# A routed mixture of experts behind a grouped convolution: every chunk routed alone, and the queues' order rewritten around it

## The edit

Every chunk is a batch of its own, so `EARLY` becomes 4 (still chunk 4) and the small tiles hold four columns instead of eight. `rank(n - 2)` moves to the middle of period n, ahead of `rows_and_logits(n - 1)`. `half_rstd_t(n + 1)` stands between the second and the third transfer of `dispatch(n)`. The last chunk's dispatch stands ahead of all `pass_on`. `early_table` and its matmuls move into period 7. The routing of chunk 6 and rows of chunk 7 come ahead of the first tile. In a unit `transpose_h(u - 1)` and `h_cols(u - 1)` stand ahead of `gate_up(u, 1)` and `silu(u, 1)`. `full_table` is cut into two parts, at units 3 and 4. The first register load of each set of units is for one unit, then three at a time.

```diff
-BATCHES = [(0, 2), (2, 4), (4, 5), (5, 6), (6, 7), (7, 8)]
+BATCHES = [(n, n + 1) for n in range(CHUNKS)]
-EARLY = 2
+EARLY = 4
-BT = 2 * TT
+BT = TT
...
-                for first in range(lo, hi, 4):
+                for first, last in [(lo, lo + 1)] + [(f, min(f + 3, hi)) for f in range(lo + 1, hi, 3)]:
...
# TensorE, chunk stage
-                if n >= 1:
-                    if n == 1:
+                if n >= 2:
+                    if n == 2:
                         pe.wait_ge(upper_ready, 1)
                         pe.wait_ge(consts_ready, 1)
+                    rank(n - 2)
+                if n >= 1:
                     rows_and_logits(n - 1)
...
+                if n == CHUNKS - 1:
+                    pe.wait_ge(pad_even, CHUNKS)
+                    pe.wait_ge(pad_odd, CHUNKS)
+                    table(0, entry1, 2, T1)
                 conv(n, 1)
...
+            rows_and_logits(CHUNKS - 1)
+            rank(LAST - 1)
             pe.wait_ge(w_lo_ready, E)
             pe.wait_ge(down_loaded, 16)
             transpose_z(0)
-            rows_and_logits(CHUNKS - 1)
# TensorE, tile stage
-                if u < UNITS:
-                    gate_up(u, 1, at[u])
-                if u == 0:
-                    rank(LAST - 1)
                 if u == 2:
                     rank(LAST)
                 if 1 <= u <= UNITS:
                     if u == 1:
                         pe.wait_ge(slots_ready, LAST)
                     transpose_h(u - 1)
+                if u < UNITS:
+                    gate_up(u, 1, at[u])
# ScalarE, chunk stage: weigh(n - 2) behind pad_both(n + 1); then
+            weigh(LAST - 1)
+            copy_rows(CHUNKS - 1)
             z_heads(0)
# VectorE, chunk stage
+                if n == CHUNKS - 1:
+                    early_table()
                 residual(n, 0)
+                if n >= 2:
+                    slots(n - 2)
+                    write_weights(n - 2)
+                if n == CHUNKS - 1:
+                    early_row()
                 if n >= 1:
                     stats_t(n - 1)
+                    variance_t(n - 1)
+                    top_two(n - 1)
+                    if n == CHUNKS - 1:
+                        residual(n, 1)
+                    order_pair(n - 1)
+                    scale_gap(n - 1)
...
-                if n == 1 or n == 3:
+                if 1 <= n <= 2:
+                    stats_x(2 * n + 2)
+                    stats_x(2 * n + 3)
+                    variance_x(n + 2)
+            slots(LAST - 1)
             stats_t(CHUNKS - 1)
             variance_t(LAST)
+            write_weights(LAST - 1)
+            z_tails(0)
+            top_two(LAST)
# GpSimd
+            half_rstd_t(0)
+            rstd_x(3)
+            for n in range(CHUNKS - 1):
+                dispatch(n, 0, TT // 2)
+                half_rstd_t(n + 1)
+                dispatch(n, TT // 2, TT)
+                if n == 0:
+                    rstd_x(4)
+            dispatch(CHUNKS - 1, 0, TT)
             for u in range(U2):
-                if u == 2:
-                    dispatch(7)
```

More of the change, by code:

```diff
@@ L86, in metaformer_moe @@
         tile_id, tile_row = sb("tile_id", [P, 1]), sb("tile_row", [P, 1])
-        neghalf = sb("neghalf", [P, BT])
-        warm = sb("warm", [P, BT])
+        neghalf = sb("neghalf", [P, 2 * TT])
+        warm = sb("warm", [P, 2 * TT])
         bias, negbias = sb("bias", [P, CH]), sb("negbias", [P, CH])
@@ L273, in load_set @@
             def load_set(lo, hi, src, width, tab, row0, need0=None):
-                for first in range(lo, hi, 4):
+                for first, last in [(lo, lo + 1)] + [(f, min(f + 3, hi)) for f in range(lo + 1, hi, 3)]:
                     i = 2 * (first - lo)
-                    load_units(first, min(first + 4, hi), src, width, tab, row0 + i,
+                    load_units(first, last, src, width, tab, row0 + i,
                                None if need0 is None else need0 + i)
@@ L610, in _ @@
             for n in range(CHUNKS):
-                for b, (c0, c1) in enumerate(BATCHES):
-                    if n == c1 + 1:
-                        weigh(b)
                 if n + 1 < CHUNKS:
                     pad_both(n + 1)
+                if n >= 2:
+                    weigh(n - 2)
                 if n >= 1:
@@ L632, in _ @@
                     z_heads(u + 1)
+                if 1 <= u <= UNITS:
+                    h_cols(u - 1)
                 if u < UNITS:
                     silu(u, 1)
-                if 1 <= u <= UNITS:
-                    h_cols(u - 1)
                 if u == 1:
@@ L857, in full_table @@
                                                ).then_inc(table2_step, 1)
+            def full_table():
                 dve.wait_ge(table2_step, 7)
@@ L984, in _ @@
                     z_tails(u + 1)
-                if u == 0:
-                    slots(LAST - 1)
-                    write_weights(LAST - 1)
                 if u < UNITS:
@@ L990, in _ @@
                 if u == 0:
-                    top_two(LAST)
                     order_pair(LAST)
                     scale_gap(LAST)
+                if u == 1:
+                    early_used()
                 if u == 2:
@@ L996, in _ @@
                     write_weights(LAST)
-                    early_used()
                 if u == 3:
+                    full_counts()
+                if u == 4:
                     full_table()
@@ L1018, in half_rstd_t, with dispatch @@
                                         ).then_inc(rh_ready, 1)
[L1020 to L1026, removed]
+            def dispatch(n, first, last):
+                if first == 0:
+                    pool.wait_ge(slots_ready, n + 1)
+                    pool.wait_ge(w_ready, n + 1)
+                    pool.wait_ge(rstd_written, n + 1)
+                    pool.wait_ge(t_copied, n + 1)
+                for i in range(n * TT + first, n * TT + last):
                     nc.gpsimd.indirect_dma_start(
```

26 lines of the change are left out of this document (2 added, 24 removed).

## The program it belongs to

```python
x = x + relu(conv3x3_grouped(layernorm_c(x, 1e-6), kernel, groups=8) + bias)   # x: 16 x 16 x 16 x 128
t = x.reshape(4096, 128)
f = layernorm(t, 1e-5)
logits = f @ router_w.T                      # 8 experts
vals, idx = top_k(logits, 2); w = softmax(vals)
y = sum over the two experts e of a token: w_e * ((silu(f @ gate_e) * (f @ up_e)) @ down_e)   # 128 -> 256 -> 128
out = t + y
```

## Where the time went without the edit

| | |
|---|---|
| median of 3 runs | 274.74 us (274.47 to 276.05) |
| profiled execution | 275.38 us, its span 273.5 us |
| mean granted clock of TensorE | 0.886 |
| busy: PE, DVE, ACT, POOL | 78%, 44%, 41%, 46% of the span |
| chunk stage and tile stage | 0 to about 114 us, and from there |

### Its profile

How to read it: one execution, slowest core, us unless ns; L and a number is a source line. 1 busy time by engine, 2 the same in 40 slices (tenths; PEclk the granted TensorE clock), 3 DMA queues, 4 the chain that set the end, 5 groups by cost and what they waited for, 6 DMA issues and landing times.

```text
span 273.5 us, 4375 instructions
## 1 busy us (share of the span) xinstructions
PE 214.4 (78%) x1184; PEld 174.3 (64%) x1184; DVE 121.1 (44%) x418; ACT 111.0 (41%) x247; POOL 124.7 (46%) x141
## 2 busy tenths in 40 slices
PE   7699999818829390397873999999898999899710
PEld 7477888717728280375753777777777777777510
DVE  5254464701520907055762455555454545455400
ACT  2567565606030000133431555555554555455400
POOL 7130220780282435225574365555437655555650
PEclk9999999995775957557999799999999999999965
DMA  6997000010010000421179333445423435421100
GB/s 230 365 387 240 0 2 2 30 50 0 9 43 31 12 30 19 101 61 40 61 196 218 108 107 111 117 138 136 146 68 88 140 94 153 119 86 38 41 30 0
DMA packets 22262, 26.33 MB, mean 96 GB/s; under 512 B 4176, under 2 KB 16980, under 8 KB 22240
## 3 DMA queue, kind: packets, MB, share of 16 engines
q1 hardware_dynamic: 17888, 17.46, 21.9%
q0 software_dynamic: 4064, 8.60, 9.4%
q10 hardware_dynamic: 288, 0.01, 0.1%
HBM read 15.84 MB, written 11.41 MB: 100 GB/s over the span
## 4 chain that ended last, share of the span: by engine, by line
PE 67%; issue 9%; DVE 7%; POOL 6%; DMA 4%; ACT 1%; SPq 1%; POOLq 1%; DVEq 0%
PE ps_gu L341 13%; PE ps_y L435 12%; PE ps_gu L416 9%; PE ps_gu L418 6%; PE ps_gu L417 6%; PE ps_h L425 5%; PE ps_z L405 3%; POOL zsa L1027 3%; PE ps_gu L357 2%; PE ps_y L307 2%; DMA zt<-zsa 2%; PE ps_h L370 2%; DMA zsa<-zr 2%; PE ps_y L370 1%; POOL zsb L1036 1%
## 5 line engine op out<-in xcount | busy, mean ns | idle before, releaser
L1036 POOL DMA_INDIRECT zsb<-zt x38 | 37.0, 973 | 34.1 <-DVE zt L905 19.7
L341 PE MATMUL ps_gu<-pad,ckw 128*128 128x256 f32 x192 | 51.8, 427 | 0.0
L587 ACT ACTIVATE sg<-ps_gu,zt 128x256 f32<-128x256 f32 x76 | 36.1, 474 | 36.3 <-PE ps_gu L418 35.8
L1049 POOL DMA_INDIRECT out<-zt x38 | 36.9, 971 | 24.1 <-DVE zt L905 17.1
L435 PEld LDWEIGHTS ps_y<-wall,hT 128*128 128x128 f32 x304 | 38.3, 195 | 12.1 <-issue 11.3
L435 PE MATMUL ps_y<-wall,hT 128*128 x304 | 43.8, 288 | 2.4 <-ACT hT L594 1.5
L341 PEld LDWEIGHTS ps_gu<-pad,ckw 128*128 128x128 f32 x192 | 40.5, 216 | 7.8 <-issue 1.4
L416 PE MATMUL ps_gu<-wall,z_lo 128*128 x76 | 38.9, 512 | 7.6 <-issue 6.6
L905 DVE SCALAR_TENSOR_TENSOR zt<-ps_y,zt 128x128 f32<-128x128 f32 x76 | 23.1, 346 | 48.5 <-PE ps_y L435 48.5
L1027 POOL DMA_INDIRECT zsa<-zr x32 | 31.7, 989 | 24.3 <-DVE zr L788 15.6
L581 ACT CAST z_hi<-ps_z 128x256 fp32r<-128x256 f32 x38 | 14.2, 374 | 50.2 <-PE ps_z L405 50.2
(11 more groups left out here) (157 smaller groups left out, 229.6 us busy)
## 6 DMA issues: line engine op xcount, KB each, us to landing
zt<-zsb SPq DMA_DIRECT2D x38, 131.0 KB, 2.2
zt<-zsa SPq DMA_DIRECT2D x38, 67.0 KB, 2.0
xt<-x_rows SPq DMA_DIRECT2D x8, 256.0 KB, 7.9
ew<-gate_up_w SPq DMA_DIRECT2D x8, 256.0 KB, 7.5
xp<-x_pairs SPq DMA_DIRECT2D x8, 256.0 KB, 8.6
zsb<-nulls SPq DMA_DIRECT2D x8, 131.0 KB, 4.2
wall<-down_w SPq DMA_DIRECT2D x1, 1024.0 KB, 12.2
ckw<-conv_k SPq DMA_DIRECT2D x1, 768.0 KB, 6.9
```

The lines of the kernel that those rows point to most:

```text
L341: last = nc.tensor.matmul(dst, ckw[:, h * BANDS + k, :], pad[n % 2][:, h * IMG:(h + 1) * IMG, below:below + PAIRS, dx:dx + WW], start=k == ...
L587: nc.scalar.activation(sg[u % 2][:, s, :], ps_gu[u % 2][:, s * N:s * N + H], ACT.Silu, scale=zt[:, u % RING, s, RSTD:RSTD + 1]).then_inc(s ...
L1036: nc.gpsimd.indirect_dma_start(zsb, bass.IndirectOffsetOnAxis(row[:, SLOT_B:SLOT_B + 1].bitcast(U32), 0), row, None, bounds_check=last_row ...
L1049: nc.gpsimd.indirect_dma_start(out, bass.IndirectOffsetOnAxis(row[:, TOKEN:TOKEN + 1].bitcast(U32), 0), row[:, ACC:ACC + P], None, bounds_ ...
```

## Timing with the edit

Run time went down by 13.4%.

The changed kernel takes 238.51 us (median of 4 runs, 235.86 to 239.75) against 274.61 us before; the ratio is 0.866, 95% interval 0.856 to 0.876. The forecast was 240, range 231 to 250. A second set of six runs of the same kernel gave 238.11 us and a ratio of 0.855 (0.850 to 0.859). Its runs fall into two groups, 235.7 to 236.4 and 239.8 to 241.0; experiment 8 looks at what sets them apart. The profiled execution took 238.01 us, its span is 236.0.

The account below looks back on a forecast made before the run. The prediction took the middle stage to be bound by one loop through GpSimd's queue. Gains of 19.4, 13.4, 2.0 and 0 us cut the span from 273.5 to 238.7; execution 240.6, forecast 240, range 231 to 250.

Parts of the forecast that it names:

- one loop through GpSimd's queue: Middle stage, 62 to 130 us: TensorE waits 17.9 us for residuals, held by gap_n, which needs GpSimd's power behind eight transfers.
- The count of the period: Chunk stage: TensorE 7.17 us a period with a rank in each; VectorE's residuals by F+7.7, wanted at F+7.8.
- the chain from 91.34 to 95.03: VectorE from stats_t to gap_n in the old profile, 3.7 us, said to have four GpSimd instructions beside it.
- Part 1: Chunk stage, chunks alone, powers between transfers, ranks mid period: conv(7, 0) ends at 71.6 instead of 91.0, 19.4 us gained.
- I take full clock through them: Chunk stage: TensorE's clock assumed to stay up through waits of 0.5 and 2.1 us around VectorE's statistics of x.
- The rival that priced one fall at 3.9 us: Chunk stage: clock falls or loop is GpSimd's; one fall 3.9 us, two or longer periods 245 to 254; 22 in 100.
- The rule on the lock between VectorE and GpSimd: Chunk stage: powers beside top_two could cost up to 1.04 us a chunk, 6 us, about 246; 3 of 22.
- Part 2: From conv(7, 0)'s end to the first gate matmul at 84.0: 12.4 us instead of 25.8, 13.4 gained, VectorE the chain.
- Part 3: First gate matmul to unit 7, chunk 7's transfers first, tables split: 31.1 us instead of 33.1, 2.0 gained.
- Part 4: Tile units, transposes of h moved ahead of gate_up(u, 1): value 0, units stay 3.27 us apart, 123.6 us from unit 7.
- the bound of 0.1: Tile units, reordered transposes of h: at most 0.1 us a unit over 38 units either way, 4 us.
- The work is the same: Tile units: reason given for taking 0 from moving the transposes of h, with 0.5 us to spare.

Follow-up runs that it names:

- experiment 8: The changed kernel itself, unaltered, measured again as a control: 238.11 us, ratio 0.855, three runs at 235.7 to 236.4 and three at 239.8 to 241.0.
- Experiments 4: The changed kernel with rank(n - 2) moved from mid period back to the period's end, behind conv(n, 1): 271.22 us, ratio 0.990.
- 11: The kernel before with only the ranks moved to mid period, ahead of rows_and_logits(n - 1): 250.90 us, ratio 0.905.
- experiment 3: The changed kernel with the power half_rstd_t(n + 1) put behind all four transfers of chunk n instead of behind two: 250.57 us, ratio 0.915.
- 9: The kernel before with only the powers moved between transfers, batches and ranks as they were: 264.32 us, ratio 0.949.
- experiment 6: The changed kernel with chunk 7's transfers, dispatch(7), put back behind pass_on(1): 238.74 us, runs from 234.95 to 241.53, no ratio.
- Experiments 1: The changed kernel with gate_up(u, 1) and silu(u, 1) put back ahead of transpose_h(u - 1) and h_cols(u - 1): 241.72 us, ratio 0.880.
- 2: The kernel before with only the transposes of h and the copies h_cols moved ahead of gate_up(u, 1) and silu(u, 1): 270.57 us, ratio 0.985.

## Afterwards

### Why the prediction was right, and where it was only lucky

*The bound.* Right in part: there is a loop from transfers to power to residual to rows. But the prediction called the middle stage one loop through GpSimd's queue. Experiments 4 and 11 show that the place of the rank on TensorE was the greater part: it alone takes away 25 us, and giving it up costs 33 of 36. That loop goes from TensorE's rank to VectorE's `slots`, and from there down VectorE's own list to the residual that TensorE waits for; it needs no GpSimd. The list of waits of before pointed at it: VectorE waited 28.3 us for ranks, and 10.7 us at `gap_n`:

```profile
DVE place L768 <- PE ps_y L380: 15.4, 2, 8.3
DVE place L768 <- PE ps_h L380: 12.9, 3, 7.9
DVE gap_n L757 <- issue: 7.5, 1, 7.5
DVE gap_n L757 <- POOL rh L1017: 3.2, 1, 3.2
```

The power's place is some 12 us either way (3, 9). The count of the period had both in it, which is why the sum held. Two readings were off by one without weight: the page's row has nine slices at 9 ahead of the first 5, not ten, and beside the chain from 91.34 to 95.03 lay three GpSimd instructions, not four (one of them, at 92.38, a power beside `top_two`).

*Part 1.* The period was right (7.13 against 7.17), and the waits nearly (3.3 against 2.6 us). The step that failed is "I take full clock through them": in the profile the clock fell behind the wait of 2.28 us and conv(7, 0) ended at 75.7, 4.1 us late. Without the fall it ends at 72.1 (experiment 8), 0.5 from the count. The rival that priced one fall at 3.9 us had the mechanism, and nearly the size (3.2). Whether the clock falls differs from run to run, so that a forecast of one value for this step was luck either way.

*The rule on the lock between VectorE and GpSimd.* In the profile of after the powers of four columns take 1.01 to 1.10 us. GpSimd's transfers take 0.97 to 1.04, but for the first, 1.18, which took as long before. VectorE's steps of `top_two` beside the power at 66.81 take 0.15 to 0.19, like the others. The Trainium skill, SBUF — State Buffer, "Who interferes with whom", says that a VectorE instruction with two inputs in SBUF contends with a GpSimd instruction that reads SBUF. The prediction's estimate from it was up to another 1.04 us a chunk; no power here is more than 0.06 us above the 1.04 of before.

*Part 2.* 11.2 us against 12.4. The chain was VectorE's as written. It was 0.5 us ahead at the start (the residual ahead of the early table began at 75.16), and `top_two` up to the residual took 2.1 us instead of 2.4; the early table took 2.2 instead of 2.0. The wait before the last chunk's transposes was 1.72 us (some 2.5 forecast), and the load was hidden.

*Part 3.* 29.4 against 31.1. `base_i` was ready at 102.6 (101.8 forecast), the null tiles began at 103.9, unit 7 followed 13.8 us after `base_i`; down(1) waited 1.52 us (1.5). From the first gate matmul to `base_i` it took 15.7 us where the count had 17.8. Unit 1 began 3.2 us behind that matmul (2.7 counted), but the three units from there took 11.2 us, down(1)'s wait in them, where the count had 13.3 with 2 us for half clock. From `base_i` on it took 13.8 instead of 13.3. That GpSimd's order is worth nothing there was right (experiment 6).

*Part 4.* Wrong in its value: it took 0 and gave 0.13 us a unit, above the bound of 0.1, and 4.0 us from unit 7 on (123.6 against 119.6), just at the bound of 4. Experiments 1 and 2 put 3 to 4 us on it. "The work is the same" was the step that failed: the order changed the unit itself. That it changed which weight load has to wait for what is my reading, and no run isolates it. The rows ahead of the prediction had shown no gap on TensorE, and a busy share doesn't show such steps; the spacing of the rows does.

So the span was only 2.7 us off (236.0 against 238.7) by luck. The four parts erred by +4.1, −1.2, −1.7 and −4.0 us; the two large ones, the clock and the unit, went opposite ways and cancelled, and the middle two are what is left. In an execution without the fall the first error is 0.5.

### What to carry to other kernels

Where engines pass a chunk round, write down for each hand-over the earliest time in the period at which its input is there; a short step (a rank of 0.2 us) placed behind a long one (2.6 us of convolution) can cost more than any long step. Edits to such a loop don't add: 25 and 12 us alone were 27 together. Measure a full period of a busy engine by the spacing of its rows, not by its busy share, before you call a reordering free.

### What was not expected of the hardware

A wait of 2.3 us on TensorE can leave the granted clock up (1.00 from 44 to 50 us) or bring half clock (0.50) in two executions of one program, 3.2 us of 236. The runs of one kernel then fall into groups some 4 us apart, and a median of few runs says little about a gain of that size. The shortest wait in a chunk stage here with slow convolution behind it is 1.91 us (experiment 3, 24 parts in 7.05 us). Seven issues of null tiles take 3.5 us of SyncE, and with them out of the way the landing of the other seven is the next limit (2.7 us).
